# Six unused products at the head of TensorE's program, and the keys ahead of the network's mean and two row broadcasts

### Which function is being tuned?

```python
x = L0_attn_x                                  # 2 x 1024 x 256, float32
xn = _layernorm(x, axis=-1)
# attention: q, k, v = xn @ W.T; RMS norm and rotary positions on q and k;
# softmax over keys with 0 <= dist <= 64; out = ctx @ Wo.T
s = _L0_attn_ref(xn, Wq, Wk, Wv, Wo, qn_w, kn_w)
# ffn, on the last token of each batch:
x_norm = layer_norm(xn, in_gamma, in_beta)
thought = x_norm[:, -1, :] @ agg_w + agg_b
for _ in range(4):
    t = layer_norm(thought, pn_gamma, pn_beta)
    t = gelu(t @ d1_w + d1_b)
    thought = thought + (t @ d2_w + d2_b)
broadcast = (thought @ bc_w + bc_b)[:, None, :]
out = xn + sigmoid(xn @ gate_w + gate_b) * broadcast
g = silu(layer_norm(out, out_gamma, out_beta))
return x + s * g
```

### What was edited?

TensorE's program starts with `warm:0` and `warm:1`, and `warm:2` follows `rep:0`; each is two float32 products of a constant 128x128 tile with itself, into the half of `net` that nobody reads before `d1T:0` writes it. `xT:1` goes ahead of `rep:2`, and `xT:2` and `K:1` ahead of `mean:0`; `rep:1` comes between `mean:0` and `K:2`, and `var:0` behind `K:2`. ScalarE copies the two transposes ahead of the rows and squares `K:1` ahead of `rows:1`. VectorE does `xn:1` right behind `stats:1` and `xn:2` ahead of `cen:0`. The orders of GpSimd and of the DMA queues, the lists of banks and everything behind stay.

```diff
--- before.py
+++ after.py
@@ -47,21 +47,21 @@
 
 
 PE_ORDER = units("""
-    rep:0 rep:2 mean:0 xT:1 var:0 rep:1 xT:2 K:1 K:2 Q:0 xT:0 Q:4 V:1 aggm:0 V:2 mean:1 Q:1 var:1 K:0 d1:0 kT:2 Q:6
+    warm:0 warm:1 rep:0 warm:2 xT:1 rep:2 xT:2 K:1 mean:0 rep:1 K:2 var:0 Q:0 xT:0 Q:4 V:1 aggm:0 V:2 mean:1 Q:1 var:1 K:0 d1:0 kT:2 Q:6
     d1T:0 Q:3 T:1 Q:7 G:1 d2:0 Q:2 d2T:0 Q:5 mean:2 G:2 var:2 T:4 T:6 kT:1 T:3 T:0 kT:0 S:6 d1:1 S:3 d1T:1 T:5 S:4
     T:2 S:1 S:5 X:6 d2:1 S:2 T:7 d2T:1 C:6 X:4 mean:3 S:0 var:3 X:5 C:4 X:2 S:7 d1:2 C:2 d1T:2 O:4 X:3 X:7 X:1 d2:2
     C:1 d2T:2 C:3 mean:4 C:7 var:4 O:6 d1:3 O:7 d1T:3 X:0 C:5 d2:3 C:0 d2T:3 O:5 bc:0 O:0 O:2 O:1 O:3
 """)
 
 ACT_ORDER = units("""
-    rows:2 xTe:1 rows:1 xTe:2 ksq:1 ksq:2 qsq:0 qsq:4 ve:1 ve:2 qsq:1 ksq:0 zrow:0 kTe:2 qsq:6 gelu:0 qsq:3 qsq:7
+    xTe:1 xTe:2 rows:2 ksq:1 rows:1 ksq:2 qsq:0 qsq:4 ve:1 ve:2 qsq:1 ksq:0 zrow:0 kTe:2 qsq:6 gelu:0 qsq:3 qsq:7
     gate:1 trow:0 qsq:2 qsq:5 gate:2 qTe:4 qTe:6 kTe:1 qTe:3 qTe:0 zrow:1 exp:6 gelu:1 exp:4 trow:1 exp:5 qTe:7
     exp:2 exp:1 exp:3 exp:0 zrow:2 exp:7 gelu:2 pTe:7 trow:2 cTe:1 cTe:3 cTe:7 zrow:3 gelu:3 cTe:5 trow:3 cTe:0
     silu:2 silu:1
 """)
 
 DVE_ORDER = units("""
-    stats:1 wplus:0 identb:0 stats:2 xn:1 cen:0 xn:2 fve:0 ft:0 stats:0 xn:0 tab:0 tab:2 krot:2 xTe:0 krot:1 tab:1
+    stats:1 xn:1 wplus:0 identb:0 stats:2 xn:2 cen:0 fve:0 ft:0 stats:0 xn:0 tab:0 tab:2 krot:2 xTe:0 krot:1 tab:1
     kcos:1 qrot:0 qrot:4 kadd:1 qcos:4 agg:0 qcos:0 qadd:4 qadd:0 cen:1 kcos:2 fve:1 kadd:2 ft:1 qrot:1 ve:0 qcos:1
     krot:0 qadd:1 kcos:0 kadd:0 zz:0 qrot:6 qcos:6 qTe:1 qadd:6 qmul:6 qrot:3 gbias:1 qcos:3 qadd:3 qmul:3 th:0
     cen:2 gbias:2 fve:2 qrot:5 qrot:2 qcos:5 ft:2 kTe:0 qadd:5 qcos:2 mx:6 qadd:2 qrot:7 mx:3 zz:1 qTe:5 qcos:7 mx:4
@@ -445,6 +445,14 @@
                 nc.tensor.matmul(bank_of("rep", i)[:, 0:row.shape[1]], ones[:, :], row, start=True,
                                  stop=True).then_inc(pe["rep"], 1)
 
+            def warm():
+
+                eng.wait_ge(p_init, 1)
+                for half in range(2):
+                    last = nc.tensor.matmul(net_turned[:, 128 * half:128 * half + 128], mean_w[:, :], mean_w[:, :], start=True,
+                                            stop=True)
+                last.then_inc(pe["warm"], 1)
+
             def turn_x(n):
                 after_dve(eng, "xn", n)
                 eng.wait_ge(l_ident, 16)
@@ -598,6 +606,8 @@
                     turn_x(i)
                 if kind == "rep":
                     replicate(i)
+                if kind == "warm":
+                    warm()
                 if kind == "K":
                     if i == 0:
                         history()
```

### What did one profiled run look like?

One profiled execution on the slowest core, in us unless ns is written; L12 is line 12 of the kernel. 1 busy time (PEld: TensorE's weight loads), 2 busy tenths in 40 slices (PEclk: granted clock), 3 DMA queues, 4 the chain that ended last, 5 costly groups with the idle time before them and its releaser, 6 DMA issues.

```text
span 97.2 us, 1626 instructions; the slowest of 8 cores (94.5 to 97.2 us)
## 1 busy us (share of the span) xinstructions
PE 87.1 (90%) x496; PEld 57.7 (59%) x496; DVE 61.1 (63%) x151; ACT 48.1 (49%) x193; POOL 36.6 (38%) x62
## 2 busy tenths in 40 slices
PE   1832999999998799999999999999999999999960
PEld 1202444344642445455978979996868776878840
DVE  0440561058999999973899996999653203219780
ACT  0520140575225659836857999999944034120110
POOL 2330230455966958844725160465000200003630
PEclk9999999999999999999999999999999999999998
DMA  2879999999999810000000000000000000000003
GB/s 62 187 180 346 300 271 337 386 224 319 291 343 324 250 56 0 0 0 0 0 0 10 0 0 0 0 0 3 7 0 0 0 0 7 0 0 0 0 3 108
DMA packets 4061, 9.76 MB, mean 100 GB/s; under 512 B 594, under 2 KB 1811, under 8 KB 3796
## 3 DMA queue, kind: packets, MB, share of 16 engines
q1 hardware_dynamic: 3760, 9.57, 32.3%
q10 hardware_dynamic: 292, 0.08, 0.5%
HBM read 8.99 MB, written 0.26 MB: 95 GB/s over the span
## 4 chain that ended last, share of the span: by engine, by line
PE 77%; DMA 7%; POOL 5%; DVE 2%; issue 2%; ACTq 1%; ACT 1%; POOLq 0%; DVEq 0%
PE bank L393 15%; PE bank L530 15%; PE bank L519 8%; PE bank L494 7%; DMA colv<-cols 7%; PE bank L414 6%; PE net L568 4%; PE net L578 4%; PE bank L474 4%; PE bank L502 4%; PE bank L489 2%; POOL t L759 2%; PE bank L445 2%; PE net L585 2%; PE bank L463 1%
## 5 line engine op out<-in xcount | busy, mean ns | idle before, releaser
L651 ACT ACTIVATE junk<-bank 128x128 bf16<-128x128 f32 (+1 forms) x44 | 11.5, 276 | 11.7 <-PE bank L393 6.7
L393 PE MATMUL bank<-Wq,xT 128*128 128x512 f32 x32 | 15.4, 604 | 0.0
L530 PE MATMUL bank<-Wo,cT 128*128 128x256 f32 x64 | 14.9, 383 | 0.0
L530 PEld LDWEIGHTS bank<-Wo,cT 128*128 128x128 f32 x64 | 11.8, 190 | 2.2 <-ACT cT L659 0.8
L667 ACT ACTIVATE prob<-bank,nb 128x128 f32<-128x128 f32 x32 | 11.3, 421 | 0.0
L651 ACT ACTIVATION_READ_ACCUMULATOR junk<-bank 128x1 f32 (+1 forms) x44 | 9.1, 206 | 0.0
L779 POOL TENSOR_TENSOR frs<-fve,neghalf 128x1 f32<-128x1 f32 x5 | 3.2, 630 | 15.3 <-DVE fve L907 15.3
L494 PEld LDWEIGHTS bank<-kTb,qT 128*128 128x128 f32 x64 | 8.4, 192 | 0.2
L494 PE MATMUL bank<-kTb,qT 128*128 128x128 f32 x64 | 8.4, 275 | 0.0
L393 PEld LDWEIGHTS bank<-Wq,xT 128*128 128x128 f32 x32 | 5.5, 190 | 4.9 <-issue 4.7
L732 POOL TENSOR_TENSOR rq<-sse,neghalf 128x4 f32<-128x4 f32 x8 | 8.1, 1015 | 0.6
(11 more groups left out here) (115 smaller groups left out, 167.0 us busy)
## 6 DMA issues: line engine op xcount, KB each, us to landing
Wq<-wq SPq DMA_DIRECT2D x4, 512.0 KB, 11.1
Wo<-wo SPq DMA_DIRECT2D x4, 512.0 KB, 20.2
d_s<-d1w SPq DMA_DIRECT2D x1, 1024.0 KB, 12.1
d_s<-d2w SPq DMA_DIRECT2D x1, 1024.0 KB, 18.1
Wk<-wk SPq DMA_DIRECT2D x2, 256.0 KB, 5.7
Wv<-wv SPq DMA_DIRECT2D x1, 512.0 KB, 8.3
Vb<-Va SPq DMA_DIRECT2D x3, 128.0 KB, 10.0
xt<-x SPq DMA_DIRECT2D x2, 128.0 KB, 2.4
```

What stands on the lines that cost most here:

```text
L393: last = nc.tensor.matmul(dst, xT[:, n, c, :], w[:, c, :], start=(c == 0), stop=(c == DC - 1))
L530: last = nc.tensor.matmul(projected(n), cT[:, slot(CT_SLOTS, s), 128 * h:128 * h + 128], Wo[:, G * j + h, :], start=(s == first_of(n) and ...
L651: last = nc.scalar.activation(junk[rows_, at % 2, 128 * h:128 * h + 128], bank_of(of, i)[rows_, 128 * h:128 * h + 128], ACT.Square, accum_ ...
```

### How fast was the old version?

| | us |
|---|---|
| median of 3 runs | 99.11 |
| the runs | 99.11, 100.76, 99.0 |
| the profiled execution, time | 99.01 |
| its span on the slowest core (6) | 97.2 |
| spans of all cores | 94.5 to 97.2 |

### What was predicted before the run?

TensorE, almost never idle from 9.13 us on, was taken to set the end: d1 moves with VectorE's 3.3 to 4.9 us and the shift reaches the end. 99.1 less 3.9 is 95.2 us, range 93.5 to 97.7 us.

### Faster or slower?

The edit cost 1.8% of the run time.

| | before | after |
|---|---|---|
| median, us | 99.06 (4 runs) | 100.77 (4 runs, 100.5 to 100.86) |
| ratio | | 1.0185, 95% interval 1.0141 to 1.023 |
| profiled execution, time | 99.01 | 100.5 |
| its span, slowest core | 97.2 (core 6) | 98.7 (core 2) |

The account below looks back on a forecast made before the run.

Parts of the forecast that it names:

- Keys near 8 us: TensorE's first key: needs only xn (about 5 us) and Wk (7.4 to 7.8 us), so it starts near 8 us.
- The second key done between 11 and 13 us: TensorE, end of the second key: 11 to 13 us instead of 19.1 us, 6 to 8 us earlier.
- The slow case of the forecast: TensorE at slow rate through the keys: VectorE's first step on the variance comes at 13.0 us, at fast rate 11.3 us.
- fve between 11.3 and 13.0 us: VectorE's first step on the variance, now behind the second key: moves from 10.91 us to 11.3 or 13.0 us.
- the wait for the squares, to be saved: VectorE's 5.4 us wait for the squares of the second key, ahead of its rotation, goes away.
- VectorE's rotation of the keys, put at 15.5 to 17.2 us: VectorE behind its tables: the rotation starts at 15.5 to 17.2 us instead of 20.4 us, 3.3 to 4.9 us earlier.
- d1 moves as VectorE moves, 3.3 to 4.9 us earlier: TensorE's d1 waits for VectorE and GpSimd behind the rotation, so it moves 3.3 to 4.9 us earlier, through to the end.
- The products: Six unused products at the head of TensorE: they fill time that was idle.
- The way it could fail: New TensorE gaps lower its rate; queries and values behind the third transpose run slowly until 25 us, giving back 3 us: 98.3 us.

### Why was the prediction wrong?

The prediction said 95.2 us, 4% faster; the kernel went from 99.06 to 100.77 us, ratio 1.0185 (1.0141 to 1.023).

**The main cause.** The slower time is a loss and a smaller gain on the slowest core. The network's variance, now behind the second key, delays VectorE and GpSimd: from the first query to the first product of the network's first layer (d1) it takes 15.32 us on all eight cores, 13.14 us before, a loss of 2.18 us. Against it stands what the early keys gave: on the slowest core the first query starts at 18.29 us, not 19.01 us, a gain of 0.72 us. Behind d1 the slowest cores of both take 65.0 to 65.1 us. The difference, 1.46 us, is the later start of that product, and the span grew with it from 97.2 to 98.7 us. The first term is shown in isolation: with only the variance moved behind the second key, the kernel before had 15.32 us there too. The second is so small because on three of the eight cores profiled (three to five in each execution, by their spans) TensorE stayed at half rate through both keys, and that is shown as well: with the one-row broadcast between the keys replaced by a product of 128 rows, which leaves out the output norm's rows, the second key took 1.88 us on all eight cores, where three cores had 3.78 us. (The values multiplied differ too, and a lower clock later on hid what this alone is worth in time.) With that replacement and the variance put back behind the mean the kernel took 0.9991 (0.9963 to 1.0019) of the time before: no loss is left over.

**Keys near 8 us: right.** The prediction had the first key start near 8 us, since it needs only the normed tile and its weights. It started at 8.5 to 8.7 us; xn was ready at 5.05 us, and the weights were there.

**The second key done between 11 and 13 us: wrong, and the step that sank the sum.** The product behind it started at 14.6 us on the best core and at 18.0 us on the slowest. Part is plain arithmetic, to be had from the rows before: a key is four instructions, at the slow 0.85 us that is 3.4 us; two keys, 0.35 us of mean and 2.0 us of broadcast from 8.66 us end at 17.8 us. I had put 3 to 5 us for all. At the full rate it is an estimated 4.9 us, from the rows of core 0 after the rise (1.8 us a key, 0.2 us of mean, 1.05 us of broadcast). The slow case of the forecast was therefore no slow case: it had the full rate from the first key on. Part is the clock: TensorE was busy from 1.13 us on almost without a gap on the slowest core, and the rate rose at about 11 us on the best core and at about 20 us on the slowest.

**fve between 11.3 and 13.0 us: wrong by the same step.** fve is VectorE's first step on the variance, ahead of its rotary tables and its rotation of the keys. It came at 14.9 us (core 0) to 18.5 us (core 2). The chain behind it was read well: fve to tables took 2.95 us, as before, so the tables came at 17.8 to 21.4 us, and the wait for the squares, to be saved, had become a wait for the variance: 5.36 us before and after on the slowest cores. VectorE's rotation of the keys, put at 15.5 to 17.2 us, moved from 20.4 us to 22.5 us on the slowest cores, and from 17.9 us to 18.9 us on core 0.

**d1 moves as VectorE moves, 3.3 to 4.9 us earlier: wrong in size and incomplete.** d1 came 1.46 us later on the slowest core. Between the first query and d1 lies GpSimd, which works in a fixed order: the norm of the history's x (lrs) ahead of the two key norms (kr). Before, on the slowest core, it had done lrs long before the keys came:

```profile
12.96 0.54 POOL L732 TENSOR_TENSOR lrs<-lve,neghalf 64x1 f32<-64x1 f32 x1
...
18.44 1.02 POOL L732 TENSOR_TENSOR kr<-kve,neghalf 128x4 f32<-128x4 f32 x1
```

After, lrs waits for VectorE's statistics, which wait for fve: lrs at 20.52 us, and the key norms at 21.31 and 23.30 us in one queue with the query norms. Behind that queue comes the scaling of the queries (t) on GpSimd, which on the chain that ended last leads to d1:

```profile
27.51 2.04 POOL t L759 x2
...
28.97 2.04 POOL t L769 x2
```

The first row is from the slowest core before, 8.50 us behind its first query; the second from the slowest after, 10.68 us behind it. That is the whole 2.18 us, although the first query itself was 0.7 us early. Part of it is the first key norm itself: it took 1.74 us, beside VectorE's tables, and 1.02 us before, when it ran without them. With the variance back in front, on a core whose rate rose in time, it was 13.15 us from first query to d1 again.

**The products: right to put nothing for them.** Added alone to the kernel before they gave 1.0025 (0.9993 to 1.0057); the first key starts at half rate with and without.

**The way it could fail was named in kind, with too low a time.** I said that gaps might let the rate fall again behind the third transpose, and gave 98.3 us, a time outside my own range of 93.5 to 97.7 us. I gave 16% to a change within 2% and 4% to slower; the measured 1.85% with its interval lies at the border of the two. The rate was the risk, but earlier: it didn't rise. With the variance moved early it did fall back on five cores (granted clock 0.50 from 15 to 18 us on one of them), so both occur.

The Trainium skill, "TensorE: Matmul & The Clock Gate", Part 1, says that half rate is the default and activity lifts it, and that the moment of the change varies from run to run. The traces agree: 0.85 us an instruction at first on every core, 0.43 us later, and other cores were late in each of the four executions. Between the cores of one execution it varied as well, from about 11 us to about 20 us. By that rule alone the products at the head would have been expected to help; the measurement (1.0025) decides against it here.

### What carries over to other kernels?

Price work ahead of the rise of TensorE's rate at the slow rate, instruction by instruction, and read the rise on every core: the slowest core is the time. Here a product with one row in its contraction didn't bring the rise on as one of 128 rows did, and 1.5 us of mean, wait and variance between the keys delayed it on five of eight cores; so try to keep such products, and waits, out of the first dense stretch. And before a small product on TensorE is moved back, follow the in-order queues behind it: here one of 0.43 us held VectorE for 5.4 us and GpSimd behind it.

### What did the runs show of the hardware?

The half rate at the start stands in the durations (0.85 against 0.43 us an instruction of 512 columns) while the granted clock of the same stretch reads 1.00, as on the slowest core of the changed kernel (the third number from the end):

```profile
14.40:18.00 3.60, 3.60 (x5) 1.51 (x5) 0.00 (x0) 0.60 (x1) 0.00 (x0) 1.00 1.03 336
```

A fallback in the middle reads 0.50. The two durations are those of the two levels, 1.2 and 2.4 GHz.

In some executions the granted clock fell to 0.81, at 23 to 25 us in the traces looked at, and stayed there, in both cores of a pair (0 and 1, 2 and 3, 4 and 5, or 6 and 7), with spans of 107 to 110 us. It came in 17 of 23 executions of the kernels whose third transpose waits 1.3 us behind the late variance on cores at full rate by then (the changed kernel 2 of 8, the changed kernel without the products 5 of 5, the kernel before with a late variance 6 of 6, the changed kernel with 128 rows in the broadcast's place 4 of 4), in 2 of 43 of the kernel before, and in none of 34 of the four others (the changed kernel with the variance early, with the broadcast behind the keys, and with both causes out; the kernel before with the products). That the wait and the burst behind it set it off is a guess from this count. The wait alone is not enough: in the kernel before with a late variance two cores had it and kept 1.00. The changed kernel's first four executions, all without the fall, leave open that the chip matters too. The Trainium skill, "TensorE: Matmul & The Clock Gate", Part 1, knows a peak-current limit of 13/16 that takes a whole die. 13/16 agrees with 0.81, but here it took pairs of cores, in some executions one pair alone while the other six cores kept 0.99 to 1.00, and the measurement decides.
